# Row transposes of tile 1 moved ahead of the first Gram, and other gates for the gathers

**Profile.** One profiled execution on the slowest core, in us unless ns is written; L12 is line 12 of the kernel. 1 busy time (PEld: TensorE's weight loads), 2 busy tenths in 40 slices (PEclk: granted clock), 3 DMA queues, 4 the chain that ended last, 5 costly groups with the idle time before them and its releaser, 6 DMA issues.

```text
span 506.2 us, 14882 instructions
## 1 busy us (share of the span) xinstructions
PE 388.1 (77%) x6214; PEld 349.5 (69%) x6214; DVE 233.8 (46%) x505; ACT 131.0 (26%) x165; POOL 284.5 (56%) x264
## 2 busy tenths in 40 slices
PE   2578466298669967799469977698776986789997
PEld 2477356198549956699368966598675984669986
DVE  4766083067215553176234672154631636317441
ACT  2265011024102332044021241022310313203432
POOL 6888577663446664474564744477444766537200
PEclk9959578589789998799778995799867998879999
DMA  7996322213113311123112131124111231111000
GB/s 194 271 248 152 110 50 69 55 36 98 32 39 81 113 43 31 43 68 110 36 41 69 47 104 32 31 75 123 29 31 31 75 119 37 36 31 38 26 1 0
DMA packets 22270, 36.18 MB, mean 71 GB/s; under 512 B 12662, under 2 KB 13310, under 8 KB 22252
## 3 DMA queue, kind: packets, MB, share of 16 engines
q1 hardware_dynamic: 13996, 19.01, 13.4%
q0 software_dynamic: 8256, 16.92, 12.9%
HBM read 35.90 MB, written 0.01 MB: 71 GB/s over the span
## 4 chain that ended last, share of the span: by engine, by line
PE 68%; issue 19%; DVE 5%; DMA 3%; another core or an unknown queue 2%; ACT 1%; SPq 1%; DVEq 0%
PE emb_ps L693 27%; PE gram_ps L738 15%; PE mlp_ps L761 7%; PE emb_ps L729 6%; PE mlp_ps L775 5%; DVE onehot L564 3%; PE emb_ps L709 3%; DMA ids_b<-in_ids_mm 3%; PE mlp_ps L783 1%; PE emb_ps L828 1%; PE emb_ps L840 1%; PE mlp_ps L745 1%; SPq L276 1%; DVE embT L580 1%
## 5 line engine op out<-in xcount | busy, mean ns | idle before, releaser
L415 POOL DMA_INDIRECT rows<-in_tbl,idx x256 | 277.5, 1084 | 186.9 <-PE gram_ps L738 62.3
L693 PE MATMUL emb_ps<-onehot,parts 125*128 125x256 f32 x1280 | 171.6, 294 | 35.0 <-issue 14.4
L693 PEld LDWEIGHTS emb_ps<-onehot,parts 125*128 125x128 f32 x1280 | 164.3, 199 | 42.4 <-issue 20.6
L564 DVE TENSOR_SCALAR onehot<-ids_b,row_of 128x512 fp32r<-128x512 int32 x320 | 130.4, 482 | 93.0 <-PE emb_ps L693 38.5
L738 PE MATMUL gram_ps<-embT 128*32 128x26 f32 x4096 | 78.9, 221 | 72.8 <-issue 71.0
L738 PEld LDWEIGHTS gram_ps<-embT 128*32 128x32 f32 x4096 | 65.2, 141 | 89.7 <-issue 89.4
L451 ACT ACTIVATE embT<-emb_ps 128x512 f32<-128x512 f32 x40 | 49.1, 1227 | 146.6 <-PE emb_ps L693 81.2
L586 DVE STREAM_TRANSPOSE turned<-gram_ps 128x832 f32<-128x832 f32 x16 | 16.8, 1050 | 136.4 <-PE gram_ps L738 136.4
L459 ACT ACTIVATE embT<-emb_ps 128x512 f32<-128x512 f32 x32 | 36.8, 1236 | 85.4 <-PE emb_ps L729 85.4
L580 DVE COPY embT<-emb_ps 128x512 f32<-128x512 f32 x32 | 35.6, 1184 | 12.3 <-PE emb_ps L729 8.1
L729 PE MATMUL emb_ps<-ident,rows 128*128 128x128 f32 x256 | 38.8, 313 | 2.7 <-issue 1.9
(11 more groups left out here) (40 smaller groups left out, 110.3 us busy)
## 6 DMA issues: line engine op xcount, KB each, us to landing
ids_b<-in_ids_mm SPq DMA_DIRECT2D x8, 896.0 KB
ids_b<-in_ids_mm SPq DMA_DIRECT2D x16, 256.0 KB
rows<-in_tbl,idx POOLq DMA_INDIRECT x256
embT<-in_tbl SPq DMA_DIRECT2D x6, 448.0 KB
w_sb<-in_tbl SPq DMA_DIRECT2D x2, 448.0 KB
turned<-in_tbl SPq DMA_DIRECT2D x1, 560.0 KB
w_sb<-in_W_top SPq DMA_DIRECT2D x1, 512.0 KB
turned<-in_tbl SPq DMA_DIRECT2D x1, 448.0 KB
```

What stands on the lines that cost most here:

```text
L415: pool.indirect_dma_start(rows[:, t, n, :], None, tables[f], bass.IndirectOffsetOnAxis(idx[:, t, f:f + 1], 0), engine_sem=gathers_written) ...
L564: last = nc.vector.tensor_scalar(onehot[:, k % OH:k % OH + LOOK_TABLES, c, :], ids_b[:, k:k + LOOK_TABLES, :], row_of[:, c:c + 1], None, A ...
L693: last = nc.tensor.matmul(emb_ps[BANK[k]][:, m * W:(m + 1) * W], parts[0:MP, f, part, c * D:(c + 1) * D], onehot[0:MP, f % OH, c, :], star ...
```

**Starting point.**

- median of 3 runs: 506.9 us (502.67 to 509.31)
- profiled execution, its own time: 508.05 us
- its span: 506.2 us
- mean granted TensorE clock: 0.858 of full speed
- busy: PE, DVE, ACT, POOL: 77%, 46%, 26%, 56%
- chain that ended last, by engine: PE 68%, issue 19%, DVE 5%, DMA 3%
- idle of PE ahead of Gram matmuls (L738): 72.8 us, of it 71.0 us "issue"

**Reference program.**

```python
def reference(dense_ctx, ids, tbl_0, ..., tbl_26, W_top1, b_top1, W_top2, b_top2, W_top3):
    e = jnp.stack([tbl_0[ids[:, 0]], ..., tbl_26[ids[:, 26]]], axis=1)       # 2048 x 27 x 128
    dot = jnp.einsum('bnd,bmd->bnm', e, e)
    z = dot.reshape(2048, 27 * 27)[:, [i * 27 + j for j in range(1, 27) for i in range(j)]]
    h = jnp.concatenate([z, dense_ctx], axis=1)                              # 2048 x 367
    h = jnp.maximum(h @ W_top1 + b_top1, 0.0)                                # 512
    h = jnp.maximum(h @ W_top2 + b_top2, 0.0)                                # 256
    return h @ W_top3                                                        # 1
```

**Modification.** Tile 1's groups 0 to 2 (`EARLY = 3`) are transposed ahead of the first Gram of a pair, and group 3 after it; the second half of the first layer and the second layer are put between them. The gates of the gathers are two for a pair: the last group of tile 1 waits until the three early groups are transposed, and from the third gather (`AHEAD = 2`) of the next pair on GpSimd waits until VectorE has made the last copy that the second Gram needs. The 26 gathers behind that have no further gate but that on their buffer. VectorE, ScalarE and the waits of TensorE on banks follow the new order; the loads of the first layer's weights count on the semaphore of the other constants. Pair 0 keeps its order.

```diff
--- before.py
+++ after.py
@@ -75,7 +75,8 @@
 IDS = [range(0, 2), range(2, OH), range(OH, NM + 1)]
 
 
-CALLS_AFTER = [{3: 6}, {3: 8}]
+EARLY = 3
+AHEAD = 2
 
 
 def ids_part(k):
@@ -103,6 +104,8 @@
 TAIL_MOVES = 5
 N1, N2 = H1 // P, H2 // P
 
+CONSTS = 16 * (sum(1 + (n % 16 > 0) for n in K1) + 4)
+
 
 def first_layer_rows():
 
@@ -177,7 +180,6 @@
         s_x_stage = sem("s_x_stage")
         s_x_high = sem("s_x_high")
         s_x_low = sem("s_x_low")
-        s_w1 = sem("s_w1")
         s_stage = [sem(f"s_stage{k}") for k in range(NM)]
         s_high = sem("s_high")
         s_low = sem("s_low")
@@ -325,7 +327,7 @@
             sp.wait_ge(s_low, NM)
             for c in range(KCH):
                 at = sum(K1[:c])
-                load_in_two(sp, w1_sb[:, c, :], W1[at:at + K1[c], :], s_w1)
+                load_in_two(sp, w1_sb[:, c, :], W1[at:at + K1[c], :], s_const)
             sp.dma_start(w2_sb[:], W2.rearrange("(k p) n -> p k n", p=P)).then_inc(s_const, 16)
             with nc.allow_non_contiguous_dma(reason="short vectors, once"):
                 sp.dma_start(w3_sb[:], W3.rearrange("(k p) n -> p (k n)", p=P)).then_inc(s_const, 16)
@@ -384,20 +386,14 @@
 
 
 
-                if isinstance(p, int) and p == 0:
-                    return
-                if t == 0:
-                    if k == 1:
-                        pool.wait_ge(emb_filled, (p - 1) * JOBS + row_job(0, NT - 1) + 1)
-                    elif k == 2:
-                        pool.wait_ge(gram_filled, (p - 1) * TILES + 1)
-                    elif k == 3:
-                        pool.wait_ge(emb_filled, (p - 1) * JOBS + row_job(1, NT - 1) + 1)
-                elif k == 0:
-                    pool.wait_ge(gram_filled, p * TILES)
-                else:
-
-                    pool.wait_ge(emb_filled, p * JOBS + k)
+                if t * NT + k == NT + EARLY:
+
+                    pool.wait_ge(emb_filled, p * JOBS + row_job(1, EARLY - 1) + 1)
+                    pool.sem_inc(pool_waited, 1)
+
+            def second_gram_begins(p):
+
+                pool.wait_ge(emb_dve, (p + 1) * DVE_JOBS)
                 pool.sem_inc(pool_waited, 1)
 
             def body(p, first, last):
@@ -408,8 +404,11 @@
 
                         past(pool, emb_filled, (p - 1) * JOBS + row_job(t, k) + 1)
                         pool.sem_inc(pool_waited, 1)
-                        keep_step(p, t, k)
+                        if not first and (t or k):
+                            keep_step(p, t, k)
                         for n in TR[k]:
+                            if not first and t == 0 and n == AHEAD:
+                                second_gram_begins(p - 1)
                             f = GATHERED[n]
                             one_queued((p * TILES + t) * NG + n + (TILES if first and t else extra))
                             pool.indirect_dma_start(rows[:, t, n, :], None, tables[f],
@@ -489,7 +488,7 @@
                     for t in range(TILES):
                         move_z(p, t)
                 elif step == 1:
-                    act.wait_ge(s_const, 16 * 4)
+                    act.wait_ge(s_const, CONSTS)
                     bias_relu(h1, b1_sb, p, 2, (0, 1))
                 elif step == 2:
                     bias_relu(h1, b1_sb, p, 3, (2, 3))
@@ -517,11 +516,12 @@
                     for k in range(NT):
                         if not BY_DVE[row_job(t, k)]:
                             move_rows(p, t, k)
-                    if not first:
-                        layers(p - 1, 2 + t)
+                        if not first and t and k == 0:
+                            layers(p - 1, 2)
                     if first and t == 0:
                         split_x_high()
                 if not first:
+                    layers(p - 1, 3)
                     layers(p - 1, 4)
 
             sweep_alike(act, body)
@@ -640,21 +640,23 @@
                         make_half(p, h)
                 if not last and not first:
                     make_two(p + 1, 0)
-                for t in range(TILES):
-                    for k in range(NT):
-                        if BY_DVE[row_job(t, k)]:
-                            move_rows(p, t, k)
-                    if t:
-                        fill_z(p, 0)
-                    if first and t == 0:
-                        split_x_low()
-                        dve.wait_ge(s_x_low, 1)
-                    if first and t:
-                        make_two(p + 1, 0)
-                    if not last and not first and t == 0:
+                move_rows(p, 0, 1)
+                move_rows(p, 0, 3)
+                if first:
+                    split_x_low()
+                    dve.wait_ge(s_x_low, 1)
+                    flip(p, 0)
+                    move_rows(p, 1, 1)
+                    move_rows(p, 1, 3)
+                    fill_z(p, 0)
+                    make_two(p + 1, 0)
+                else:
+                    move_rows(p, 1, 1)
+                    if not last:
                         make_two(p + 1, LOOK_TABLES)
-                    if t == 0:
-                        flip(p, 0)
+                    flip(p, 0)
+                    fill_z(p, 0)
+                    move_rows(p, 1, 3)
                 if first:
                     make_two(p + 1, LOOK_TABLES)
 
@@ -671,7 +673,7 @@
 
 
                 before = [j for j in range(job) if BANK[j] == BANK[job]]
-                if before and not before[-1] < row_job(1, 0) <= job:
+                if before and job < row_job(1, 0 if isinstance(p, int) and p == 0 else EARLY):
                     wait_moved(pe, p, before[-1])
 
             def lookup(p, k):
@@ -699,8 +701,8 @@
 
             def lookup_x(p):
 
+
                 bank_free(p, XJOB)
-                pe.wait_ge(s_x_low, 1)
                 for h in range(XHALVES):
                     pe.wait_ge(s_onehot, NM + (p - 1) * NE + NM + h + 1)
                     for part in range(PARTS):
@@ -730,7 +732,7 @@
                 done.then_inc(emb_filled, 1)
 
             def gram(p, t):
-                emb_moved(p, t)
+                emb_moved(p, t, isinstance(p, int) and p == 0)
                 past(pe, s_turned, p * TILES + t)
                 for g in range(G):
                     for q in range(Q):
@@ -764,9 +766,6 @@
                 if call == 2 * KCH - 1:
                     done.then_inc(mlp_filled, 1)
 
-            def first_layer_rest(p, call):
-                first_layer(p, 1, call)
-
             def second_layer(p, call):
 
                 m, n = call // N1, call % N1
@@ -784,10 +783,13 @@
                                             start=(m == 0), stop=(m == N2 - 1))
                 done.then_inc(mlp_filled, 1)
 
-            def emb_moved(p, t):
+            def emb_moved(p, t, first):
                 done = [row_job(t, k) for k in range(NT)]
                 wait_moved(pe, p, max(j for j in done if BY_DVE[j]))
-                wait_moved(pe, p, max(j for j in done if not BY_DVE[j]))
+                by_act = max(j for j in done if not BY_DVE[j])
+
+                if first or t or by_act + EMB_BANKS >= row_job(1, EARLY):
+                    wait_moved(pe, p, by_act)
 
             def lookups(p, first):
                 for k in range(LOOK):
@@ -795,8 +797,7 @@
                     if not first and k == 0:
                         transpose_both(p - 1)
                     if not first and k == 2:
-                        pe.wait_ge(s_w1, 16 * sum(1 + (n % 16 > 0) for n in K1))
-                        pe.wait_ge(s_const, 16 * 4)
+                        pe.wait_ge(s_const, CONSTS)
                         for call in range(2 * KCH):
                             first_layer(p - 1, 0, call)
                 if first:
@@ -808,16 +809,28 @@
                 lookups(p, first)
                 if first:
                     pe.wait_ge(s_pad, 2)
-                for t in range(TILES):
-                    calls = 0
-                    for k in range(NT):
-                        transpose_rows(p, t, k)
-                        for _ in range(0 if first else CALLS_AFTER[t].get(k, 0)):
-                            (first_layer_rest, second_layer)[t](p - 1, calls)
-                            calls += 1
-                    gram(p, t)
-                if not first:
-                    third_layer(p - 1)
+                if first:
+                    for t in range(TILES):
+                        for k in range(NT):
+                            transpose_rows(p, t, k)
+                        gram(p, t)
+                    return
+                for k in range(NT):
+                    transpose_rows(p, 0, k)
+                for k in range(EARLY):
+                    transpose_rows(p, 1, k)
+                    if k == 0:
+                        for call in range(2 * KCH):
+                            first_layer(p - 1, 1, call)
+                gram(p, 0)
+                for call in range(N1):
+                    second_layer(p - 1, call)
```

(6 more changed lines are left out.)

**Effect.** The edit cost 35.7% of the run time.

The kernel became slower: 704.0 us (median of 10 runs, 684.8 to 707.8) against 507.0 us (502.2 to 509.4) before; the ratio is 1.357, 95% interval 1.343 to 1.371. The ratio counts the fast runs alone, which after the change are three (684.8, 688.5 and 692.7 us), and the profiled execution is one of the slow ones, some 2% longer. Its span is 701.5 us against 506.2 us.

A forecast was written before the change was run, and what follows sets the result against it. Gathers were to set the pace: about 39.5 us plus about 10 us gives 49.5 us a pair against 61.9 us; six pairs save 6 x 12.4 = 74 us, less a little for partly caught Grams: 437 us, range 415 to 470.

The forecast's parts named there:

- Step 1: In both Grams of a pair: released gathers' traffic comes about 1.9 us in, a Gram of 2.35 us stays nearly quiet.
- The pace of a Gram beside gathers, 7.7 matmuls per us: In a Gram while gathers run: 72 matmuls needed 9.3 us, about 7.7 per us; used to size the slower case.
- The slower outcome: At the low clock gathers catch each Gram's last 85 matmuls, 11 us each; pair about 63 us, 515 us; slower 0.05.
- Step 2: From second Gram to next pair's first Gram: gathers set the pace, 26 take 36 us, about 39.5 us in all.
- the model of a quiet pair: The last pair before the change, with two quiet Grams, needs 49.1 us; changed pairs were forecast at 49.5 us.
- Gathers beside a Gram hold it back: In the Grams: beside gathers TensorE issues a few matmuls, then waits; with none in flight 256 matmuls take 2.35 us.
- a gather needs about 1.4 us on GpSimd: On GpSimd after the second Gram begins: 26 gathers in a row at 1.08 + 0.30 us are 36 us.

**Why the prediction was wrong.**

**The main cause.** While many gathers follow one another without a pause, TensorE soon issues hardly anything, in a Gram and in the lookups alike. The change took away the gates that broke the gathers up, so in each pair 26 of them go in an unbroken row of 35 us that begins with the second Gram. That Gram took 39 us in place of 7.5 to 10 us, a pair 88.8 us in place of 61.9 us, and the stretch from pair 6's second Gram to the last pair's 83.2 us in place of 49.1 us: 6 x 26.9 + 34.1 = 195.5 us, the whole difference of the profiled spans (701.5 and 506.2 us). The kernel takes 704.0 us in place of 507.0 us. With the new order of work but the old gates it took 512.6 us. With the new gates and five more waits inside the row, which tie groups of four gathers to lookups, it took 547.1 us.

**Step 1, that a released gather's traffic comes about 1.9 us into the Gram, when that is nearly through, failed.** The prediction took GpSimd's 0.9 us of reaction and 0.95 us for the gather as a grace period. In pair 3 VectorE's copy released the gathers at 332.71, TensorE began the Gram only at 333.34, since it had the second layer to finish, and the first gather started at 333.69; TensorE's first gap came at 333.93, 0.24 us later. TensorE stops soon after a gather's start (0.2 us in this Gram, up to 1.6 us in others). 45 matmuls of 256 were through. The first Gram did not become quiet either: six gathers ran beside it, and it took 9.5 to 11.1 us in pairs 1 to 5.

**The pace of a Gram beside gathers, 7.7 matmuls per us, was mis-sized.** It came from a Gram with seven gathers beside it. In a row of 26 it falls further: 54 matmuls in 36 us, 1.5 per us. The slower outcome was named, with released gathers catching the Grams, but at 11 us for each Gram and 515 us in all; the second Gram alone lost some 30 us in each pair. The 11 us were also too little by the prediction's own figures: 1.9 us into a Gram of 15.3 ns a matmul, 132 matmuls are left and not 85, which at 7.7 per us is 17 us.

**Step 2, that the gathers then set the pace, failed as well.** It takes for granted that the lookups run undisturbed beside a row of 26 gathers, a cost that the prediction put at nothing, and it carried the gain. With both groups of gathers released only behind the Grams, both Grams took 2.3 to 2.9 us, just what was forecast of them, and the kernel still took 626.6 us: 163.8 us of idle time then stood ahead of the lookups' matmuls. So moving the release behind the Grams does not save the forecast of 437 us. The trace of before had it: in pair 1, where 19 gathers went in a row behind a Gram, the lookups got one matmul every 0.7 to 2.1 us from 84 to 102 us. The last pair, taken as the model of a quiet pair at 49.1 us, is no such case. It has no next pair to fetch for, and beside its lookups run only 16 gathers, four and then 12 behind a wait for a lookup, which cost the lookups nothing that shows. Its timeline in the trace of before (L693 the lookups, L415 the gathers):

```profile
455.00 7.82 PE L693 MATMUL emb_ps<-onehot,parts 125*128 125x256 f32 x64
...
456.19 1.01 POOL L415 DMA_INDIRECT rows<-in_tbl,idx  x1 [1.83 <-PE emb_ps L693]
...
465.07 7.92 PE L693 MATMUL emb_ps<-onehot,parts 125*128 125x256 f32 x64
...
471.68 0.95 POOL L415 DMA_INDIRECT rows<-in_tbl,idx  x1 [0.30 <-issue]
```

**What was right.** Gathers beside a Gram hold it back; a gather needs about 1.4 us on GpSimd (26 in 35.3 us, 36 forecast); and the forecast counted no cost for the new order of transposes and layers, which with the old gates has none that shows (512.6 us, ratio to before 1.005).

**What stays open** is what of a gather holds TensorE back. Bytes and rows are not it: with an eighth of the bytes the kernel took 709.0 us, with a quarter of the rows 700.6 us. That TensorE then uses up a stock of instructions is inferred and not shown: a Gram, at 9 to 15 ns a matmul, stops 0.2 to 1.6 us after a gather's start; lookups, at 0.13 us a matmul, stop after some 8 us where the row starts right behind a Gram, and after 15 us where it starts behind a pause of 16 us; and GpSimd too shows up to 3.1 us of "issue" late in a row. The Trainium skill, "Runtime: NRT & Kernel Launch", section "Instruction fetch mechanics", says that a sequencer fetches its instructions by a DMA queue of its own, in blocks of 16 KiB (256 instructions). The profile after agrees on the size: its instruction queue has 21 packets, 0.34 MB. But it has no packet in that queue from 200 to 370 us, while the second Grams of pairs 2 and 3 crawl (245.19 to 284.54 and 333.34 to 372.68 us), so as far as the profile records it they don't wait for such a block. Late in a row their matmuls come one by one, 0.7 to 2.8 us apart, and no run here shows what they wait for.

**What to carry to other kernels.**

Gates between the gathers that GpSimd issues can be what keeps TensorE busy: before taking them away, look in the trace for a stretch where gathers already run without a pause, and read what every kind of TensorE work does there, not only the kind that suffers visibly. A rate under interference that was read from a short burst does not hold for a much longer row. Keep such rows short, leave a pause ahead of a stretch of many short matmuls such as a Gram, and don't start a row right behind it.

**What the runs showed of the hardware.**

A gather's cost to TensorE did not depend on its size: 512 or 64 bytes a row, 128 or 32 rows, the second Gram took 39 us. GpSimd's own time for a gather hardly depended on it either: at the median 0.94 us for either row length and 0.87 us for a quarter of the rows. The Trainium skill, "Perfetto Trace Analysis", section "DMA Instruction — SWDGE (GPSIMD)", says that this span ends when the descriptors are made, not when the data have moved; the equal 0.94 us for an eighth of the bytes agrees.
